# Attention and expert chain: four shared PSUM banks for score units and small steps, product ahead of the last unit, shorter norms

**Profile.** How to read it: one execution, slowest core, us unless ns; L and a number is a source line. 1 busy time by engine, 2 the same in 40 slices (tenths; PEclk the granted TensorE clock), 3 DMA queues, 4 the chain that set the end, 5 groups by cost and what they waited for, 6 DMA issues and landing times. The chain is left out here.

```text
span 1305.7 us, 25241 instructions
## 1 busy us (share of the span) xinstructions
PE 1099.6 (84%) x8548; PEld 659.4 (51%) x8548; DVE 784.0 (60%) x1887; ACT 618.0 (47%) x1331; POOL 391.5 (30%) x1038
## 2 busy tenths in 40 slices
PE   3699998899985777787899898979887887888998
PEld 1255444576542665454444444445555655655555
DVE  2578887435764115566787778697657655434343
ACT  1276664554653343455566655655443433532221
POOL 2343333422436013453333314332334322100000
PEclk9999997899987798788898998999989977979999
DMA  8544444563435342556554534524253533101000
GB/s 229 172 137 143 131 121 149 165 193 84 134 108 152 108 150 76 166 154 190 166 150 147 164 118 131 151 88 127 72 158 103 158 104 112 57 13 41 25 9 9
DMA packets 173240, 158.76 MB, mean 122 GB/s; under 512 B 12682, under 2 KB 147210, under 8 KB 173066
## 3 DMA queue, kind: packets, MB, share of 16 engines
q1 hardware_dynamic: 168920, 142.02, 36.5%
q0 software_dynamic: 4192, 15.12, 3.8%
HBM read 91.56 MB, written 67.63 MB: 122 GB/s over the span
## 5 line engine op out<-in xcount | busy, mean ns | idle before, releaser
L1055 ACT ACTIVATE prob<-e_ps 128x512 f32<-128x512 f32 (+1 forms) x768 | 399.4, 580 | 167.8 <-PE e_ps L1570 135.2
L1218 DVE TENSOR_REDUCE nmax<-s_ps 128x1 f32<-128x512 f32 x512 | 327.1, 682 | 124.2 <-PE s_ps L1535 123.6
L1570 PE MATMUL e_ps<-Qst,Kst 75*128 75x256 bf16 x1408 | 250.6, 290 | 13.9 <-DMA Qst<-mrow 9.7
L1535 PE MATMUL s_ps<-Kst,Qst 72*128 72x512 bf16 x512 | 195.0, 407 | 41.0 <-DVE nmax L1218 27.7
L1586 PE MATMUL av_ps<-prob,Vx 128*32 128x256 f32 (+1 forms) x3072 | 219.2, 407 | 0.0
L1570 PEld LDWEIGHTS e_ps<-Qst,Kst 75*128 75x128 bf16 x1408 | 128.9, 102 | 128.4 <-issue 59.0
L1586 PEld LDWEIGHTS av_ps<-prob,Vx 128*32 128x32 f32 x3072 | 85.0, 116 | 91.9 <-issue 51.6
L980 POOL TENSOR_TENSOR mparts<-nmax,zeros 128x8 bf16<-128x8 f32 x128 | 26.7, 209 | 348.2 <-issue 338.1
L1059 ACT ACTIVATE OT<-av_ps 128x256 f32<-128x256 f32 x128 | 49.1, 384 | 162.8 <-PE av_ps L1586 162.4
L1227 DVE TENSOR_REDUCE nmax<-s_ps 128x2 f32<-128x512 f32 x128 | 84.8, 685 | 64.6 <-PE s_ps L1549 62.0
L1223 DVE TENSOR_REDUCE nmax<-s_ps 128x2 f32<-128x512 f32 (+1 forms) x96 | 65.2, 685 | 57.6 <-PE s_ps L1545 57.4
(11 more groups left out here) (189 smaller groups left out, 1672.4 us busy)
## 6 DMA issues: line engine op xcount, KB each, us to landing
q_parts<-qp SPq DMA_DIRECT2D x96, 192.0 KB, 2.4
k_parts<-kp SPq DMA_DIRECT2D x48, 384.0 KB, 3.5
Qst<-q_parts SPq DMA_DIRECT2D x128, 144.0 KB
Kst<-k_parts SPq DMA_DIRECT2D x64, 288.0 KB
k_parts<-kp SPq DMA_DIRECT2D x48, 192.0 KB, 2.6
Kst<-k_parts SPq DMA_DIRECT2D x64, 144.0 KB
ctxT<-in_ctxT SPq DMA_DIRECT2D x16, 256.0 KB, 4.5
FB<-xs_rows SPq DMA_DIRECT2D x22, 128.0 KB, 2.3
```

The lines of the kernel that those rows point to most:

```text
L1055: act.activation(prob[:, RING_AT[st] % RING, half * 512:half * 512 + w], e_ps[:, x % EBANKS, 0:w], ACT.Exp).then_inc(e_drained, 1)
L1218: ve.tensor_reduce(nmax[:, g, u, h % GH:h % GH + 1], s_ps[:, c % SBANKS, :], AX.X, ALU.max, negate=True).then_inc(s_drained, 1)
L1535: last = pe.matmul(s_ps[:, c % SBANKS, :], Qst[0:ROWS, par, s, u * P:u * P + P], Ks[0:ROWS, par, s, :], start=True, stop=True)
L1570: last = pe.matmul(o, Ks[0:KROWS, par, h, t * P:t * P + P], Qst[0:KROWS, par, h, :], start=True, stop=not a.rope)
```

**Old kernel.**

- time, median of 3 runs: 1306.16 us (1304.36 to 1318.72)
- the profiled execution's own time: 1307.47 us
- span in the profile: 1305.7 us
- TensorE busy: 1099.6 us, 84%
- VectorE busy: 784.0 us, 60%
- ScalarE busy: 618.0 us, 47%
- GpSimd busy: 391.5 us, 30%
- granted TensorE clock, mean: 0.923

**Computes.**

```python
x = x + tanh(g_xattn[0]) * L0_xattn(layernorm(x), ctx, ctx)         # attention 0: 512 keys
x = x + tanh(g_ffn[0])   * L0_ffn(layernorm(x))                     # 8 experts, top 1
# L1_xattn, on layernorm(x):
h = mha(hs, hs, hs);   y = ln(hs + h, ln1_g, ln1_b)                 # attention 1: 256 keys
h = mha(y, ctx, ctx);  y = ln(y + h, ln2_g, ln2_b)                  # attention 2: 512 keys
h = relu(y @ fc1_w + fc1_b) @ fc2_w + fc2_b; y = ln(y + h, ln3_g, ln3_b)
x = x + tanh(g_xattn[1]) * y
# L1_ffn, on layernorm(x):
u = x + attention(rmsnorm(x, g1))            # attention 3: 256 keys, rotated q and k, causal
u = u + moe(rmsnorm(u, g2))                  # 4 experts, top 2, silu(x w1) * (x w3) @ w2
x = x + tanh(g_ffn[1]) * u
```

**Patch.**

1. `s_ps` (three banks) and `misc` (one) become `sm_ps`, four banks. With 512 keys the score units go round three and the small steps have one; with 256 keys each has two. Every bank has its own pair of semaphores for filled and drained, and TensorE gets explicit waits where a small step needs the result of another that may now lie in another bank.
2. The part of the product due in a slot is placed ahead of the slot's last score unit, not behind it.
3. Norms: the affine norm becomes two scalar_tensor_tensor instructions per tile, (x - mean) * gain and then * rstd + shift, the first ahead of the reciprocal root; the rms norm becomes one. `proj` and `apply` of the batches move to earlier places, in the rotated attention also `maxT`, and `v` to a later one.
4. The choice of the first router is cut into three steps at three places.
5. The blank stores are cut into 22 stores of one tile, spread over batches 1 to 3, and the router's constants `m0c` are loaded in batch 0, both no longer ahead of the first step.

```diff
-        it[11] = [("proj", n, None)]
-        it[14] = [("apply", n, None)]
+        it[10 if a.rope else 11] = [("proj", n, None)]
+        it[12 if a.rope else 14] = [("apply", n, None)]
     else:
         it[8] = [("resid", n, None)]
-        it[12] = [("apply", n, None)]
+        it[10] = [("center", n, None)]
+        it[13] = [("apply", n, None)]
...
-        put(n, 15, ("f.norm", i, None))
-        put(n + 1, 0, ("f.gain", i, None))
-        put(n + 1, 1, ("f.shift", i, None))
+        put(n, 15, ("f.center", i, None))
+        put(n + 1, 0, ("f.scale", i, None))
...
+    put(0, 5, ("m0.const", 0, None))
+    for k in range(2 * NT):
+        put(1, 4 + 2 * k, ("m0.fill", k // NT, k % NT))
...
-    put(5, ("maxT", n, 2))
-    put(9, ("maxT", n, 3))
+    put(4 if a.rope else 5, ("maxT", n, 2))
+    put(8 if a.rope else 9, ("maxT", n, 3))
...
-        put(10, ("v", n + 1, None))
+        put(12 if a.rope else 10, ("v", n + 1, None))
...
         units = [s_units(*x) for x in ahead]
+        product = []
         if s >= a.gs:
-            units += [[("AV", n, (s // a.gs - 1, x))] for x in range(a.avs) if ...]
+            product = [("AV", n, (s // a.gs - 1, x)) for x in range(a.avs) if ...]
...
+        if product:
+            units.insert(max(1, len(units) - 1), product)
...
-EBANKS, SBANKS = 3, 3
+EBANKS, SMBANKS = 3, 4
+
+def banks():
+    at, uses, last, wide = {}, [0] * SMBANKS, list(range(-SMBANKS, 0)), True
+    for i, st in enumerate(STEPS):
+        if st[0] == "S":
+            wide = att(st[1]).keys == SC
+        elif st[0] not in MISC_KINDS:
+            continue
+        split = 3 if wide else 2
+        allowed = range(split) if st[0] == "S" else range(split, SMBANKS)
+        b = min(allowed, key=lambda x: last[x])
+        at[st] = (b, uses[b])
+        uses[b] += 1
+        last[b] = i
+    return at
...
-            late(m0c[:, :], dram["m0c"])
...
-            for g in range(B // HALF):
-                blank = dram["blank"].unsqueeze(0).to_broadcast([NT, TILE, D])
-                sp.dma_start(xs_rows[g].rearrange("(n r) d -> n r d", r=TILE), blank).then_inc(blank_stored, 16)
...
+            def center_gain(L, dst, src, gain, t):
+                for i in range(t):
+                    ve.scalar_tensor_tensor(out=dst[:, i, :], in0=src[:, i, :], scalar=L["mv"][:, i, 0:1],
+                                            in1=vecs[:, VI[gain], :], op0=ALU.subtract, op1=ALU.mult)
+
+            def scale_shift(L, dst, src, shift, t):
+                for i in range(t):
+                    last = ve.scalar_tensor_tensor(out=dst[:, i, :], in0=src[:, i, :], scalar=L["rstd"][:, i:i + 1],
+                                                   in1=vecs[:, VI[shift], :], op0=ALU.mult, op1=ALU.add)
+                return last
...
-                        apply_norm(LA, t3, newres[:, par, :, :], QT, rms=a.tail == "rms")
-                        ve.drain()
                         if a.tail == "rms":
-                            ve.tensor_tensor(dst, t3, over("att3_g", QT), ALU.mult).then_inc(norm_ready, 1)
+                            scale_rms(LA, dst, newres[:, par, :, :], "att3_g", QT).then_inc(norm_ready, 1)
                         else:
-                            ve.tensor_tensor(t4, t3, over(a.name + "_g", QT), ALU.mult)
-                            ve.drain()
-                            ve.tensor_tensor(dst, t4, over(a.name + "_b", QT), ALU.add).then_inc(norm_ready, 1)
+                            scale_shift(LA, dst, t3, a.name + "_b", QT).then_inc(norm_ready, 1)
...
-                if st in MISC and MISC[st]:
-                    pe.wait_ge(misc_drained, MISC[st])
+                if st in BANK and BANK[st][1]:
+                    pe.wait_ge(drained(st), BANK[st][1])
```

More of the change, by code:

```diff
@@ L197, in put @@
         it.setdefault((n + p // 16, p % 16), []).extend(steps)
+    put(0, 5, ("m0.const", 0, None))
+    for k in range(2 * NT):
+        put(1, 4 + 2 * k, ("m0.fill", k // NT, k % NT))
     for b in range(B):
         if b % HALF < HALF - 1:
-            for p, kind in ((3, "m0.gate"), (6, "m0.choose"), (9, "m0.rank")):
-                put(b + 2, p, (kind, b, None))
+            put(b + 2, 3, ("m0.gate", b, None))
+            for k in range(3):
+                put(b + 2, 5 + k, ("m0.choose", b, k))
+            put(b + 2, 9, ("m0.rank", b, None))
     for g in range(B // HALF):
@@ L205, in moe0_items @@
         n = last + 1
-        for p, kind in ((11, "m0.gate"), (12, "m0.choose"), (13, "m0.rank")):
-            put(n, p, (kind, last, None))
+        put(n, 11, ("m0.gate", last, None))
+        for k in range(3):
+            put(n, 12, ("m0.choose", last, k))
+        put(n, 13, ("m0.rank", last, None))
         for k in range(3):
@@ L335, in body @@
         units = [s_units(*x) for x in ahead]
+        product = []
         if s >= a.gs:
-            units += [[("AV", n, (s // a.gs - 1, x))] for x in range(a.avs) if (x + 1) * a.gs // a.avs - 1 == s % a.gs]
+            product = [("AV", n, (s // a.gs - 1, x)) for x in range(a.avs) if (x + 1) * a.gs // a.avs - 1 == s % a.gs]
         elif n > lo:
             p = att(n - 1)
-            units += [[("AV", n - 1, (NG - 1, x))] for x in range(p.avs) if (x + 1) * a.gs // p.avs - 1 == s]
+            product = [("AV", n - 1, (NG - 1, x)) for x in range(p.avs) if (x + 1) * a.gs // p.avs - 1 == s]
+        if product:
+            units.insert(max(1, len(units) - 1), product)
         tiles = TILE_ITEMS.get((n, s), [])
@@ L431, in count @@
     return at
-MISC = count(MISC_KINDS)
 SLOT = count(E_KINDS)
-UNIT = count(("S",))
-EBANKS, SBANKS = 3, 3
+EBANKS, SMBANKS = 3, 4
[13 more added lines that the diff above has]
+    return at
+BANK = banks()
 def half_at(st, half):
@@ L477, in ring_users @@
         else:
-            user[c] = ("misc", MISC[("m1.down", st[1], st[2][0])] + 1)
+            user[c] = ("bank", ("m1.down", st[1], st[2][0]))
     return user
@@ L679, in program @@
         av_drained = sem("av_drained")
-        misc_filled = sem("misc_filled")
-        misc_drained = sem("misc_drained")
+        bank_filled = [sem(f"bank_filled{b}") for b in range(SMBANKS)]
+        bank_drained = [sem(f"bank_drained{b}") for b in range(SMBANKS)]
         q_ready = sem("q_ready")
@@ L717, in program, with bank, filled, drained @@
         VECS = 16
-        LATE = 16 * 8
+        LATE = 16 * 7
         W1 = 16 * (2 + 3 * E1)
         Y_EVEN, Y_ODD = (NT + 1) // 2, NT // 2
+        def bank(st):
+            return sm_ps[:, BANK[st][0], :]
+        def filled(st):
+            return bank_filled[BANK[st][0]]
+        def drained(st):
+            return bank_drained[BANK[st][0]]
+        def uses(st):
+            return BANK[st][1] + 1
+        def wait_filled(eng, st):
+            eng.wait_ge(filled(st), uses(st))
         def wait_drained(eng, st):
-            eng.wait_ge(misc_drained, MISC[st] + 1)
+            eng.wait_ge(drained(st), uses(st))
         def m0_tile(g, k):
@@ L749, in step @@
                     att_step(kind, n, arg)
+                elif kind == "m0.const":
+                    sp.dma_start(m0c[:, :], dram["m0c"]).then_inc(m0c_loaded, 16)
+                elif kind == "m0.fill":
+                    sp.dma_start(xs_rows[n][arg * TILE:(arg + 1) * TILE, :], dram["blank"]).then_inc(blank_stored, 16)
                 elif kind == "m0.xload":
@@ L1043, in prob_free @@
                     which, need = USER[RING_AT[st] - RING]
-                    act.wait_ge(av_filled if which == "av" else misc_filled, need)
+                    if which == "av":
+                        act.wait_ge(av_filled, need)
+                    else:
+                        act.wait_ge(filled(need), uses(need))
             def step(kind, n, arg):
@@ L1540, in att_step @@
                         for x, h in enumerate(heads):
-                            o = s_ps[:, c % SBANKS, x * w:x * w + w]
+                            o = bank(st)[:, x * w:x * w + w]
                             h += GH * g
@@ L1548, in att_step @@
                         for t in range(QT):
-                            last = pe.matmul(s_ps[:, c % SBANKS, t * SQ:t * SQ + SQ], Qst[0:ROWS, par, h, t * P:t * P + P],
+                            last = pe.matmul(bank(st)[:, t * SQ:t * SQ + SQ], Qst[0:ROWS, par, h, t * P:t * P + P],
                                              Ks[0:ROWS, par, h, 0:SQ], start=True, stop=True)
-                    last.then_inc(s_filled, 1)
+                    last.then_inc(filled(st), 1)
                 elif kind == "E":
@@ L1596, in att_step @@
                         pe.wait_ge(in_loaded[par], in_count(n))
+                    if ("xT", n, None) in BANK and kind == "q":
+                        wait_drained(pe, ("xT", n, None))
                     if kind == "q" or a.own_kv:
@@ L1608, in att_step @@
                     for t in range(a.kt):
-                        last = pe.matmul(misc[:, t * D:t * D + D], kv[:, par, t * P:t * P + P],
```

(16 more changed lines are left out.)

261 lines of the change are left out of this document (130 added, 131 removed).

**Effect.** New time over old: 0.9474, so faster.

| | before | after |
|---|---|---|
| time, median | 1310.6 us (1304.36 to 1318.72, 4 runs) | 1241.87 us (1235.95 to 1248.88, 4 runs) |
| ratio | | 0.9474, 95% interval 0.9395 to 0.9554 |
| profiled execution's own time | 1307.47 us | 1243.39 us |
| span in the profile | 1305.7 us | 1241.5 us |
| TensorE busy | 1099.6 us | 1070.0 us |

The kernel is 68.7 us faster by the medians and 64.2 us by the two profiled spans.

A forecast was written before the change was run, and what follows sets the result against it. The prediction took TensorE, busy 84% of the span, to bound the kernel, so only its 206 us of idle time and lost clock could shrink. Terms: 8 + 20 + 10 + 4 + 5 - 8 = 39 us, so 1267 us, range 1245 to 1292.

The forecast's parts named there:

- The start: Start of the kernel: TensorE's 12.8 us wait for the first keys shrinks as blank stores and router constants move; 8 us back.
- Norms and places of the rotated attention: Fourth attention: earlier projection and norm, shorter norm and second small bank bring 20 of 32 us of waits back.
- The banks: Second small bank: part of the fourth attention's 20 us, 4 us elsewhere with split router steps; two 256-key score banks add 8.
- The product ahead: 512-key attentions: product between two score units gives VectorE time in half the slots; 10 of 27.7 us score-bank waits back.
- Busy time and the clock: Stages with gaps, clock 0.85 and 0.91 of full speed: only idle time shrinks, and fewer gaps bring back 5 us of clock.
- The way to the other side: 256-key attentions: TensorE stalls behind VectorE's norm and router chains, 16 batches at 4 us, about 1323 us; slower by over 1%: 0.05.

**Why the prediction was wrong.**

The step that failed: the prediction said that only TensorE's idle time can shrink, and put at 5 us what comes back beside it with the clock. The busy time of the same 8548 matmuls fell by 29.6 us (1099.6 to 1070.0), about 18.5 us of it by a higher clock (an estimate, worked out below); the other 11 or so are put down to the new order of the matmuls, which cost 10.3 us of busy time when it was put back.

The main cause of the measured 68.7 us is that TensorE stands much less behind small steps in the 256-key attentions, which gives it back clock as well as time. Undone alone in the changed kernel (1241.87 us), going back to one small bank and three score banks there costs 25.1 us (1267.01), the long norms and old places cost 24.7 (1266.58), the product behind the last score unit 15.0 (1256.91), and the blank stores ahead of the first step 7.3 (1249.12). The four sum to 72 us; in the profiled executions they are 23.4, 22.5, 7.6 and 5.1 us. They aren't shares of the whole, as the first two overlap: in attention 3 they cost 14.9 and 16.7 us, and the stage gained 24.1. The cut of the first router's choice into three steps was not undone alone.

**The start, 8 us forecast: held.** The start is 7.6 us shorter in the trace (52.0 to 44.4 us), the wait for the first keys fell from 12.8 to 5.4 us, and with the blank stores put back both were as before (52.1 us, 12.9 us). In their new place, batches 1 to 3 of attention 0, the stores cost nothing: these batches are as long with them as without (29.3, 31.1 and 31.6 us).

**Norms and places of the rotated attention, 20 us forecast: the mechanism held, the size was near, and its parts were weighed wrongly.** The stage is 24.1 us shorter (196.0 to 171.9), and the wait for the normed rows fell from 20.8 to 2.5 us. With only the places put back and the norms short, that wait was 20.2 us again and the stage 182.4 us; with only the long norms the stage was 178.0 us. The prediction named "earlier" and "shorter" in one breath. The trace says which: in three batches the norm stood behind five steps of the router's choice on VectorE (5.5, 5.2 and 3.2 us of the 20.8), and no shortening moves it ahead of them. In the other five the waits were 2.1 us at most.

**The banks: priced in the old order.** The prediction gave the second small bank a part of those 20 us and 4 us elsewhere, and set 8 us against it for the lost third score bank. The loss came and was larger: the 256-key score units wait 10.9 + 6.7 us for VectorE, where it was 2.7 us, so 14.9 us more and not 8. The gain was larger still. But with three score banks and one small one the kernel took 1267.01 us, 25.1 us more, and 14.9 us of it in attention 3, where TensorE waited 12.7 us for the v copy and 6.4 us for the copies of the maxima to leave the only small bank. The prediction had read the worth of a second small bank from the wait for the rotated q and k in the kernel before, 11.5 us. That was the wrong price for a kernel in which the other steps move too: v had been put to a place just ahead of a transpose of the maxima, and with one small bank the transpose has to wait for its copy. Parts that use each other's room have to be priced in the new order, not in the old.

**The product ahead, 10 us forecast, 15.0 measured: the term was read from the list of waits.** The forecast was that VectorE gets time between two score units. The wait for a score bank fell only by 6.8 us (27.7 to 20.9). With the product behind again, TensorE's idle time stayed (168.8 us against 171.5) and its busy time rose by 10.3 us for the same matmuls, about 13 us at the same clock. In a batch of the 512-key attention 2 at full clock the cost was 1.06 us, 0.66 us of it in busy time. A matmul of 512 columns has a row of 0.38 us, but the next one can start after 0.22, so a gap of up to 0.16 us behind it is drawn as work. The product starts 0.31 us behind a score matmul, and with the product ahead it follows one 13 times in attention 2 instead of 54 (counted at full clock). The Trainium skill's page "TensorE: Matmul & The Clock Gate", section "Step-by-step: what each phase is for", says: "The 128-cycle drain of one matmul overlaps the 128-cycle fill of the next." By that, a matmul's drain costs nothing in a stream, and the trace agrees in kind: 0.38 us of row against 0.22 us from start to start.

**Busy time and the clock, 5 us forecast, 29.6 us measured: the step that failed.** The span fell by 64.2 us, of which 34.6 us is idle time (206.1 to 171.5). All terms but the clock's had come to 8 + 20 + 10 + 4 - 8 = 34 us. That the two are so near is partly luck: in the two 512-key attentions, with 10 us forecast, idle time fell by 1.5 us only (22.5 to 27.0 in attention 0, 29.6 to 23.6 in attention 2). The other 29.6 us is busy time of the same 8548 matmuls. TensorE has two levels, 1.2 and 2.4 GHz; a mean clock of 0.923 over 1305.7 us is 2 x 0.077 x 1305.7 = 201 us at the lower one, and 0.934 over 1241.5 us is 164 us. At half speed those 37 us fewer are worth about 18.5 us (an estimate), 3.7 times the 5 us forecast; the remaining 11 us fit the order of the matmuls, as above, which cost that much busy time when it was put back. How the clock is lost shows in the kernel before, by stretches (columns: length, then busy time of TensorE, its loads, VectorE, ScalarE and GpSimd, granted clock, DMA share, GB/s):

```profile
1042.00:1045.50 3.50, 0.00 (x0) 0.00 (x0) 2.53 (x13) 0.04 (x1) 1.23 (x5) 1.00 0.04 15
1045.50:1055.50 10.00, 8.21 (x56) 5.87 (x57) 4.02 (x10) 3.07 (x7) 1.18 (x6) 0.50 0.27 72
```

TensorE sat idle in its wait for the normed rows, and for 10 us from 1045.5 us on, in which it worked 8.21 us, its clock was 0.50, which is 1.2 GHz. The wait is in the list at 5.5 us; the slow stretch behind it is in no list. It is the usual case: of the 17 idle stretches of over 2 us that this kernel has behind its start, 15 have a stretch at the lower level in them or within 10 us behind them, and two, of 3.1 and 3.2 us, have none. The Trainium skill's page "TensorE: Matmul & The Clock Gate", section "What's actually happening", has 1.2 GHz for the idle array and 2.4 GHz for the one kept busy. By that rule fewer long waits mean fewer slow stretches, and the two traces agree (201 and 164 us). It isn't one for one: with only the old places back the wait for the normed rows was 20.2 us again and attention 3's clock 0.90, but the mean over that kernel's span was 0.936. In attention 3 it takes both parts: with norms and places alone or the second bank alone the clock stayed at 0.89 and 0.88 and busy time fell by under 1 us; with both it was 0.92 and busy time fell by 7.2 us. With both, and the product or the blank stores put back, it was 0.93. Idle time simply added up (8.6 and 6.4 us alone, 16.9 together).

**The way to the other side**, on which two score banks let TensorE stall 4 us a batch behind VectorE's norms and router choices, did not come about: the new waits are 15 us in 16 batches, about 1 us a batch.

**What had no gain.** Attention 0 is as long as before (313.9 and 314.1 us), though its batches 1 to 3 are 1.4 to 1.7 us shorter each. Batch 5, with the experts' tiles, is 7.0 us longer (63.0 to 70.0): 3.7 us of idle time (4.74 to 8.47) and 3.3 us of busy time at a clock of 0.90 instead of 0.94. It was 65.3 us with the product behind, with 7.5 us idle and the clock at 0.94. The cause of that wasn't isolated.

**What to carry to other kernels.**

Where one buffer serves a chain of small steps in a fixed order, price a second one in the order that the change makes, and look on the engine that is waited for at what stands ahead of the awaited step: earlier places, which took the norm ahead of part of the router's small instructions, brought to 2.5 us a wait that the shorter norm alone left at 20.2 us. Read a change that closes gaps in front of TensorE by busy time at full clock too, not by its idle time alone, and look behind every wait of several us for a slow stretch.

**What the runs showed of the hardware.**

- A gap after a matmul can hide in its own row: 0.38 us of row, 0.22 us to the next start; two orders of the same five groups took 1.87 and 1.67 us with no idle time written in either.
- What a matmul follows sets when it can start: at full clock in attention 2 (medians) the product with the values starts 0.31 us behind a score matmul and 0.05 us behind a transpose of the maxima.
- Clock gains didn't add here: attention 3's clock was 0.89 with neither the second small bank nor the new norms and places, 0.89 and 0.88 with one of them, 0.92 and 0.93 in three kernels with both. In the last stretch (the last batch and the experts), with the same matmuls, it went from 0.94 to 0.98 and took 4.8 us of busy time away.
- A slow stretch mostly follows a long wait: in the kernel before behind 15 of 17 idle stretches of over 2 us, one of them 10 us at 0.50 behind a wait of 5.5 us.
- The same kernel varies from run to run, in part with its clock: the changed one took 1235.95 us at a mean of 0.935, 1240.34 at 0.938 and 1248.88 at 0.924.
